# A three-layer graph convolution in split fp32: padding dropped from the third column chunk, the start, the short block and the preparation re-ordered, W3's tiles loaded one chunk later

## What was changed

It does these things. The third chunk is 330 columns wide instead of 336; the arrays in memory that are read by halves keep a stride of 1,360 columns for each half, and P1 and H2 have 2,708 columns without padding. Three matmuls on zeros run on TensorE before its first work. In the first chunk of pass 1 there are four slots instead of two, and the second block's x is normalised ahead of its adj tile. The short blocks are loaded three times, side by side, so that the matmul itself gives the repeated rows, and the zeroing and the copies behind it are gone. GpSimd's preparation of w2's operands loads and stores two operands with one DMA, and waits for the drain of the second product instead of the third. W3's tiles are loaded in the third chunk of w2 instead of the second. The last output tile but one is stored by SyncE's queue instead of ScalarE's. The diff, without context lines and without a few hunks that only follow from the others:

```diff
@@ -26 +26 @@
-WIDTH = (512, 512, 336)
+WIDTH = (512, 512, 330)
@@ -30 +30 @@
-NP = 2 * HALF
+STRIDE = 1360
@@ -44,0 +45 @@
@@ -45,0 +47 @@
+RING0 = 4
...
@@ -100 +104 @@
-    def tile(self, kind, ring):
+    def tile(self, kind, ring, loads=1):
@@ -107,0 +112,2 @@
+        j.loads = loads
+        j.raw_count = (before.raw_count if before else 0) + 16 * loads
@@ -181,2 +187,2 @@
-    tiles, steps, raws, slots, used = [], [], 0, 0, 0
-    raw_user, slot_user, raw_counts = [None] * RAW1, [None] * RING1, [0] * RAW1
+    tiles, steps, raws, used = [], [], 0, 0
+    raw_user, slot_user, raw_counts = [None] * RAW1, [None] * RING0, [0] * RAW1
@@ -214,0 +221 @@
+            second = take_x(b) if c == 0 and n == 1 else None
@@ -217,0 +225,3 @@
+            if second:
+                j.partner = second
+                steps.append(("cut", j))
@@ -219,3 +229,2 @@
-            j.slot = slots
-            slots += 1
-            user = slot_user[j.slot % RING1]
+            j.slot = n % (RING1 if c else RING0)
+            user = slot_user[j.slot]
@@ -223 +232 @@
-            slot_user[j.slot % RING1] = j
+            slot_user[j.slot] = j
@@ -227,2 +236,2 @@
-            steps.append(("cut", j))
-            if c == 0:
+            if c == 0 and n != 1:
+                steps.append(("cut", j))
@@ -230,0 +240,2 @@
+            elif c > 0:
+                steps.append(("cut", j))
@@ -303 +314 @@
-            t = p.tile("h1", True)
+            t = p.tile("h1", True, 3 if b == SHORT else 1)
@@ -421,2 +432,2 @@
-                if c == 1 and 0 < part < 5:
-                    extra = [lambda k=k: load_w3(k) for k in (2 * part - 2, 2 * part - 1)]
+                if c == 2 and part < 4:
+                    extra = [lambda k=k: load_w3(k) for k in (2 * part, 2 * part + 1)]
@@ -444 +455 @@
-        if part == 2:
+        if part == 1:
@@ -536 +547 @@
-                t = p.tile("w3", True)
+                t = p.tile("w3", True, 3 if b == SHORT else 1)
...
@@ -672,0 +684 @@
+    slots0 = place("slots0", [P, RING0 - RING1, 2, 2, BANK], F32R, after_still + 4 * H)
@@ -700,0 +713,6 @@
+    def slot1(j, part, a, c):
+        if j.slot < RING1:
+            return slots1[:, j.slot, part, a, 0:WIDTH[c]]
+        return slots0[:, j.slot - RING1, part, a, 0:WIDTH[c]]
@@ -704,0 +723,3 @@
+        return slice(half * STRIDE + START[c], half * STRIDE + START[c] + WIDTH[c])
+    def nodes(half, c):
...
@@ -792 +810 @@
-            return min(P, NP - b * P)
+            return min(P, N - b * P)
@@ -810 +828 @@
-                w = block_width(j.block)
+                w = REP if j.block == SHORT else P
@@ -846 +864 @@
-                    sp.wait_ge(rep_zeroed, 1)
+                    sp.wait_ge(warmed, 3)
@@ -924,3 +942,4 @@
-                    sp.dma_start(raw[:, r, :].rearrange("p (k i) -> p k i", k=KF)[:, :, 0:w],
-                                 P1[:, :, j.block * P:j.block * P + w].rearrange("k p i -> p k i")) \
-                        .then_inc(raw_in[r], 16)
+                    for i in range(j.loads):
+                        sp.dma_start(raw[:, r, :].rearrange("p (k i) -> p k i", k=KF)[:, :, i * STEP:i * STEP + w],
+                                     P1[:, :, j.block * P:j.block * P + w].rearrange("k p i -> p k i")) \
+                            .then_inc(raw_in[r], 16)
...
@@ -980,2 +1000,2 @@
-                    i = {S2: 2, S3: 1, S1: 0, X22: 3}[j.part]
-                    sp.wait_ge(prep_out[i], 16 * (KF + j.chunk * KF + j.pair + 1))
+                    i = {S2: 3, S3: 1, S1: 0, X22: 2}[j.part]
+                    sp.wait_ge(prep_out[i // 2 * 2], 16 * (KF + j.chunk * KF + j.pair + 1))
@@ -996,0 +1017,3 @@
+            g = pass3_groups[-1]
+            sp.wait_ge(drained, g.free_drained - 1)
+            sp.dma_start(outT[0:P, columns(1, g.chunk)], e(0, g.chunk)).then_inc(e_stored[0], 16)
@@ -1024 +1047 @@
-                    elif n + 2 <= SHORT:
+                    elif n > 1 and n + 2 <= SHORT:
@@ -1026 +1049 @@
-                    if n + 1 <= SHORT:
+                    if n != 1 and n + 1 <= SHORT:
@@ -1033,0 +1057 @@
+                    act.wait_ge(group_done, 8)
@@ -1046 +1070 @@
-                    act.copy(slots1[:, j.slot % RING1, 0, a, 0:w], raw1[:, j.raw % RAW1, a, 0:w]) \
+                    act.copy(slot1(j, 0, a, j.chunk), raw1[:, j.raw % RAW1, a, 0:w]) \
...
@@ -1049,0 +1074,2 @@
+                        centre(2)
+                        root(3)
@@ -1052 +1078 @@
-                act.wait_ge(raw_in[j.raw % RAW], 16 * (j.raw // RAW + 1))
+                act.wait_ge(raw_in[j.raw % RAW], j.raw_count)
...
@@ -1144,6 +1169,0 @@
-                elif kind == "short":
-                    g, number = a
-                    wide, told = (rep2, rep2_in) if g.phase == "h1" else (rep3, rep3_in)
-                    act.wait_ge(drained, number)
-                    for r in (1, 2):
-                        act.dma_start(wide[r * STEP:r * STEP + TAIL, :], wide[0:TAIL, :]).then_inc(told, 16)
@@ -1151,0 +1172 @@
+                    act.wait_ge(drained, g.free_drained)
@@ -1153,2 +1173,0 @@
-                        act.wait_ge(rep2_zeroed, 1)
-                        act.wait_ge(rep2_in, 32)
@@ -1157,2 +1175,0 @@
-                        act.wait_ge(rep3_zeroed, 1)
-                        act.wait_ge(rep3_in, 32)
...
@@ -1210,0 +1228,2 @@
+                        if g is pass3_groups[-1] and m == 0:
+                            continue
@@ -1255 +1274,2 @@
-                elif j.kind == "x" and j.q > 0 or j.kind == "adj" and j.partner:
+                    inverse(1)
+                elif j.kind == "x" and j.q > 1 or j.kind == "adj" and j.partner:
@@ -1257 +1277 @@
-                    if j.kind == "adj" or j.block == SHORT:
+                    if n > 1 and (j.kind == "adj" or j.block == SHORT):
@@ -1286 +1305,0 @@
-                    s = j.slot % RING1
@@ -1288,4 +1307,3 @@
-                    dve.tensor_tensor(slots1[:, s, 1, a, 0:w], raw1[:, j.raw % RAW1, a, 0:w],
-                                      slots1[:, s, 0, a, 0:w].bitcast(F32), ALU.subtract).then_inc(lo1_done, 1)
-                    if j.a == 1:
-                        inverse(1)
+                    dve.tensor_tensor(slot1(j, 1, a, j.chunk), raw1[:, j.raw % RAW1, a, 0:w],
+                                      slot1(j, 0, a, j.chunk).bitcast(F32), ALU.subtract).then_inc(lo1_done, 1)
+                    if j.chunk == 0 and j.n == 1:
@@ -1292,0 +1311,2 @@
+                        inverse(2)
+                        statistics(3)
...
@@ -1353 +1371 @@
-                        dve.tensor_tensor(rep2[0:TAIL, cols], ps[0:TAIL, g.banks[half], :], b1_rows[0:TAIL, cols],
+                        dve.tensor_tensor(rep2[0:REP, cols], ps[0:REP, g.banks[half], :], b1_rows[0:REP, cols],
@@ -1357,2 +1374,0 @@
-                    dve.memset(rep3[:, :], 0.0).then_inc(rep3_zeroed, 1)
-                    dve.wait_ge(rep3_zeroed, 1)
...
@@ -1472,0 +1489,2 @@
+                else:
+                    pool.wait_ge(lo1_done, xs1[i].ready)
...
@@ -1560,2 +1579,4 @@
-                for i, (k, a) in enumerate(((q, 0), (q, 1), (KF + q, 0), (KF + q, 1))):
-                    prep_load(i, P2[k, :, columns(a, c)], prep[:, i, 0:w])
+                for i in range(2):
+                    pool.wait_ge(prep_out[2 * i + 1], state["out"][2 * i + 1])
+                    prep_load(2 * i, P2[i * KF + q, :, :].rearrange("p (a n) -> p a n", a=2)[:, :, within(c)],
+                              prep[:, 2 * i:2 * i + 2, 0:w])
@@ -1565 +1585,0 @@
-                pool.wait_ge(prep_in[1], state["in"][1])
...
@@ -1574 +1591,2 @@
-                pool.wait_ge(prep_in[2], state["in"][2])
+                pool.wait_ge(prep_done, n + 2)
+                prep_store(0, T2[0:2, q, :, within(c)].rearrange("s p n -> p s n"), prep[:, 0:2, 0:w])
@@ -1577 +1594,0 @@
-                prep_store(2, T2[2, q, :, within(c)], y22)
@@ -1579 +1596 @@
-                prep_store(3, T2[3, q, :, within(c)], y21)
+                prep_store(2, T2[2:4, q, :, within(c)].rearrange("s p n -> p s n"), prep[:, 2:4, 0:w])
@@ -1634,0 +1652,5 @@
+            pe.wait_ge(rep_zeroed, 1)
+            for n in range(3):
+                pe.matmul(ps[:, 7, :], rep[:, 0:P], rep[:, :], start=True, stop=True).then_inc(warmed, 1)
...
@@ -1657 +1678 @@
-                                   slots1[:, s, 0, a, 0:w], slots1[:, s, 1, a, 0:w], start=j.n == 0)
+                                   slot1(j, 0, a, c), slot1(j, 1, a, c), start=j.n == 0)
@@ -1808 +1829,4 @@
-    wide = ((0, 0), (0, NP - N))
+    def halves(a):
+        return np.pad(a.reshape(len(a), 2, HALF), ((0, 0), (0, 0), (0, STRIDE - HALF))).reshape(len(a), 2 * STRIDE)
...
@@ -1816 +1840 @@
-    outT = nc.dram_tensor("outT", (F, NP), F32, kind="ExternalOutput").ap()
+    outT = nc.dram_tensor("outT", (F, 2 * STRIDE), F32, kind="ExternalOutput").ap()
@@ -1818,2 +1842,2 @@
```

(49 more changed lines are left out.)

## What the kernel has to compute

```python
h = maximum(layernorm(x), 0)              # x: 2708 x 512
h = relu(adj @ (h @ W1) + b1)             # adj: 2708 x 2708, W1: 512 x 1024
h = relu(adj @ (h @ W2) + b2)             # W2: 1024 x 1024
x = x + (adj @ (h @ W3) + b3)             # W3: 1024 x 512
```

## Where the time went without the edit

| what | before |
|---|---|
| time, median of 3 runs | 1619.76 us (1619.72 to 1619.9) |
| the profiled execution's own time | 1619.01 us |
| its span in the profile | 1617.2 us |
| TensorE busy | 1588.9 us, 98% |
| VectorE busy | 872.4 us, 54% |
| ScalarE busy | 607.4 us, 38% |
| GpSimd busy | 472.1 us, 29% |
| matmuls | 7,668, of them 2,204 on 336 columns |
| mean granted TensorE clock | 0.995 |
| share of the chain that ended last: TensorE | 86% |

### Its profile

How to read it: one execution, slowest core, us unless ns; L and a number is a source line. 1 busy time by engine, 2 the same in 40 slices (tenths; PEclk the granted TensorE clock), 3 DMA queues, 4 the chain that set the end, 5 groups by cost and what they waited for, 6 DMA issues and landing times.

```text
span 1617.2 us, 20980 instructions
## 1 busy us (share of the span) xinstructions
PE 1588.9 (98%) x7668; PEld 1369.2 (85%) x7668; DVE 872.4 (54%) x1360; ACT 607.4 (38%) x1073; POOL 472.1 (29%) x464
## 2 busy tenths in 40 slices
PE   7999999999999999999999999999999999999998
PEld 5788889988889898989898989887898887888898
DVE  8874433246553444434564445765554538766756
ACT  4442222233433332323232332543435435444444
POOL 6643654426655000000000015363602313201302
PEclk9999999999999999999999999999999999999999
DMA  8766666735477554445455568897754336787866
GB/s 275 235 197 227 215 209 201 216 120 179 149 238 226 158 152 149 138 119 148 136 173 159 173 191 298 288 308 251 240 172 122 92 88 190 249 249 220 252 193 192
DMA packets 199724, 314.87 MB, mean 195 GB/s; under 512 B 20784, under 2 KB 92808, under 8 KB 199620
## 3 DMA queue, kind: packets, MB, share of 16 engines
q1 hardware_dynamic: 163564, 230.48, 47.4%
q0 software_dynamic: 13760, 46.74, 8.7%
q10 hardware_dynamic: 22296, 36.30, 6.4%
HBM read 223.48 MB, written 89.72 MB: 194 GB/s over the span
## 4 chain that ended last, share of the span: by engine, by line
PE 86%; DMA 5%; DVE 3%; POOL 3%; issue 1%; ACT 1%; ACTq 0%; SPq 0%; POOLq 0%; DVEq 0%
PE ps L1630 28%; PE ps L1631 28%; PE ps L1632 28%; DMA prep<-P 3%; DMA T<-prep 1%; PE ps L1714 1%; POOL T L1530 1%; DVE ring L1297 1%; POOL prep L1569 1%; POOL prep L1576 1%; DMA raw<-W 1%; POOL prep L1573 1%; DVE still L1273 0%; DVE parts L1444 0%; PE ps L1659 0%
## 5 line engine op out<-in xcount | busy, mean ns | idle before, releaser
L1297 DVE TENSOR_TENSOR ring<-raw,ring 128x512 fp32r<-128x512 f32 (+2 forms) x594 | 424.0, 725 | 472.6 <-ACT ring L1071 470.1
L1071 ACT CAST ring<-raw 128x512 fp32r<-128x512 f32 (+2 forms) x594 | 337.8, 575 | 599.9 <-PE ps L1632 476.2
L1630 PE MATMUL ps<-slots,still 128*128 128x512 f32 (+1 forms) x504 | 186.2, 369 | 15.8 <-DVE still L1273 15.8
L1631 PE MATMUL ps<-slots,still 128*128 128x512 f32 (+1 forms) x504 | 185.6, 368 | 0.0
L1632 PE MATMUL ps<-slots,still 128*128 128x512 f32 (+1 forms) x504 | 185.4, 368 | 0.0
L1630 PE MATMUL ps<-ring,even 128*128 128x512 f32 (+1 forms) x480 | 175.0, 364 | 0.0
L1631 PE MATMUL ps<-ring,even 128*128 128x512 f32 (+1 forms) x480 | 174.9, 364 | 0.0
L1632 PE MATMUL ps<-ring,even 128*128 128x512 f32 (+1 forms) x480 | 174.9, 364 | 0.0
L1526 POOL DMA_DIRECT2D prep<-P x48 | 25.8, 540 | 492.8 <-DMA P<-U 438.4
L1288 DVE TENSOR_TENSOR slots<-raw,slots 128x1024 fp32r<-128x1024 f32 (+2 forms) x64 | 82.7, 1292 | 139.8 <-ACT slots L1046 139.4
L1630 PE MATMUL ps<-ring,S 128*128 128x512 f32 (+1 forms) x420 | 154.2, 367 | 2.6 <-DVE ring L1297 2.4
(11 more groups left out here) (153 smaller groups left out, 2867.2 us busy)
## 6 DMA issues: line engine op xcount, KB each, us to landing
raw<-TS SPq DMA_DIRECT2D x160, 256.0 KB, 2.9
raw<-adjT SPq DMA_DIRECT2D x138, 256.0 KB, 3.0
raw<-adjT SPq DMA_DIRECT2D x41, 512.0 KB, 4.5
TS<-made SPq DMA_DIRECT2D x20, 1024.0 KB, 6.6
raw<-TS SPq DMA_DIRECT2D x80, 168.0 KB, 2.4
raw<-HS SPq DMA_DIRECT2D x50, 256.0 KB, 2.7
raw<-P SPq DMA_DIRECT2D x45, 256.0 KB, 3.5
raw<-adjT SPq DMA_DIRECT2D x68, 168.0 KB, 2.7
```

What stands on the lines that cost most here:

```text
L1071: act.copy(hi, src).then_inc(hi_done, 1)
L1297: dve.tensor_tensor(lo, src, hi.bitcast(F32), ALU.subtract).then_inc(lo_done, 1)
L1630: pe.matmul(out, st_hi, mv_hi, start=start, stop=False)
L1631: pe.matmul(out, st_hi, mv_lo, start=False, stop=False)
```

## Forecast, written ahead of the run

TensorE was taken to bound the kernel, waiting only 23.8 us in all. Columns 5.5, start 9, w2 6.5, w3 to pass 3 3 and last store 0.5 sum to 24.5 us, or 1595.3; predicted 1595 us, range 1589 to 1605.

## On the chip

The edit hardly moved the run time (-0.19%).

The change takes 1616.62 us (median of 20 runs) beside 1619.91 us for the kernel before, measured again in the same rounds. The ratio is 0.9981 with a 95% interval of 0.9973 to 0.9988: about 3 us faster, where 24.5 were forecast. One of the 20 runs of the kernel before took 4128.52 us; it does not move the median. The profiled execution took 1616.07 us, with a span of 1614.3 us.

The account below looks back on a forecast made before the run.

Parts of the forecast that it names:

- four slots let VectorE run ahead: First chunk of pass 1: removes the wait where the short tile is cut in between; with the new order, 6 of 7.3 us.
- Some of the waits may return elsewhere: Caveat on the 24.5 us sum, without place or size; set beside the remark that some restarts gain more.
- Columns: Narrow matmuls: 0.42 ns per column, six columns fewer in 2,204 matmuls, gives 5.5 us.
- Start: First waits on VectorE: new order and four slots save 6 us, fewer half-clock restarts and warming matmuls 3 more; 9 us.
- w2: Waits on a cut and a drain: earlier start, half the DMAs, W3's tiles moved save 5 us, clock 1.5; 6.5 us.
- half the DMAs: Preparation of w2's operands: with an earlier start and W3's tiles moved, takes 5 of 5.6 us of waits.
- w3 to pass 3: The 2.4 us wait on a cut stands behind the short block's zeroing and copies; with the half clock, 3 us.
- The last store: End of the kernel: the last store's earlier issue gives 0.5 us.
- The other side: Less regular transfers and crowded short matmuls make about 200 third-chunk tiles 0.15 us late: 30 us back, 1625; slower 0.02.

## Looking back

### Why the prediction was wrong

The forecast was 1595 us, 24.5 us under the kernel before; the change measured 1616.62, about 3 us under it. The gains it named are mostly there. What it lacked is a new loss of 16 us that the change makes in pass 1. Without it the time lies in the predicted range of 1589 to 1605 us.

**The main cause, a slot collision at the chunk boundaries of pass 1.** Before, the slots were counted on through all 63 tiles, and as a chunk has 21, the tile that ends a chunk and the tile that begins the next had different slots of the two. The change numbers the slots anew in each chunk, by the tile's place, which its diff shows (`j.slot = n % (RING1 if c else RING0)`) and the list of its parts leaves out. The last tile's place is 20, which gives slot 0 with four slots and with two; the next chunk's first tile has slot 0 as well. So that first tile can be cut only when the last matmul of the chunk is done, and TensorE waits for ScalarE's cut and VectorE's rest: 2.45 us, then again 2.46 us for the second tile, whose cut waits behind the delayed drains, with the half clock after both. The two boundaries lose 8.8 and 7.5 us, where the kernel before loses nothing. With the slots counted on by one per chunk, which keeps the two tiles' slots apart, and nothing else altered, the changed kernel took 1601.45 us (ratio to the kernel before 0.989, against 0.9981); the restart put alone into the kernel before made it 1638.78 us beside 1619.33. The prediction's step that failed is its reading of the slots, "four slots let VectorE run ahead": it read the diff for how many slots there are and not for which tile each slot held last, and so its sum puts the new numbering at nothing, where it cost 16 us. "Some of the waits may return elsewhere" names neither this place nor this size.

**Columns, 5.5 us forecast for six columns fewer in each narrow matmul.** Right: the 2,204 narrow matmuls at their mean spacing went from 338.4 to 332.1 us, 6.3 us.

**Start, 9 us forecast: the second x tile is cut earlier, four slots let VectorE run ahead, and warming matmuls raise the clock.** Nearly right, 7.6 us. The first product starts 1.0 us sooner, so the 8.5 us before it weren't all unavoidable, and from its second matmul on it runs at the full spacing, behind the warming matmuls. The wait of 3.8 us in the middle of the first chunk is gone in this profile; with W3's tiles moved back, and with single transfers, the early start and the slots apart, some 1 us of it stands there. The wait before it shrank only from 3.5 us to 0.9 and 2.3 us.

**w2, 6.5 us forecast.** Mis-sized: 2.6 us. Three causes were taken together, the earlier start of GpSimd's preparation, its merged transfers and W3's tiles in another chunk. The old waits of 3.0 us in the second chunk and 2.6 us in the third are gone, but new ones came: 1.4 and 2.5 us in the first chunk and 0.5 us in the second. Moving W3's tiles back to the second chunk left the time where it was (ratio 0.998 against 0.9981), so that step of the forecast is wrong beside the new preparation. The earlier start is what helps: with single transfers and the slots apart the kernel took 0.9932 of the time before with the late start, and 0.9851 with the early one. For "half the DMAs" the runs point to the opposite sign: with the slots apart and the early start the ratio is 0.989 with merged transfers and 0.9851 with single ones. The merged transfers hold two buffers each, and in the second chunk's preparation the loads of the next step went out 17.9 to 19.3 us after the last ones, beside 15.4 to 17.2 us. By what way this makes TensorE wait is not shown. The Trainium skill, in DMA: Bandwidth & Descriptors, Rules for kernel authors, advises to coalesce many small transfers and says that under 64 KB one mostly pays overhead. Here the single ones of the wide chunks were 256 KB already. The Trainium skill, in Perfetto Trace Analysis, DMA Optimizations, says that splitting DMAs may let some start sooner, and names DMA engines that are generally idle as the case for it. Here the kernel with the split transfers was the faster at a DMA share of 0.84.

Two things stay open in w2. With the single transfers and the late start of the kernel before, but all else of the change and the slots apart, the kernel lost 13.7 us to waits and half clock there, the kernel before 7.6 us; W3's tiles stand in another chunk in the two, but whether the late start and W3's place work on each other wasn't tried. And the intervals of merged and single transfers (0.9868 to 0.9912 and 0.9834 to 0.9869) touch, and the first stores moved behind the third subtraction with the merging, so neither the size of that effect, some 6 us by the medians' ratios and 3 by the time that the first two chunks of w2 took (157.4 and 154.5 us), nor its cause is well known.

**w3 to pass 3, 3 us forecast for short blocks without zeroing and copies.** Right in size, 3.2 us in the traces. The wait of 2.4 us on a cut became one of 1.2 us, without the half clock after it; so the copies were at most a part of its cause, and no run isolated it.

**The last store, 0.5 us forecast.** From the last matmul's start to the end of the span it was 4.7 us before and 4.6 us after: nothing in this pair of profiles. But in the profiles of all four other kernels that issue this store from SyncE it was 3.3 to 3.4 us, as the last two stores landed 1.2 to 1.4 us sooner there with the same issue times. So it can be worth 1.3 us; why the changed kernel's own profile lacks it is open.

**The other side.** The strongest way to a slower kernel named transfers of 330 columns and an unpadded P1, with the triple short loads and W3's tiles. The runs give it no weight: with all of them kept and only the slots apart, the kernel stands 18 us under the one before.

### What to carry to other kernels

Where a ring of buffers is renumbered, write down for each place which tile held it last, above all where one loop's last tile meets the next loop's first; 21 tiles in a ring of two end in one slot and begin again in the other when they are counted on, and meet in the same slot when the numbers start anew. An engine that has been idle for a long time and is then released by the last instruction of another stage (22 us here) is a sign to look for. And of a change that bundles several parts, give each its own price: here one line cost 15 us and took back most of the 18 that the others had earned.

### What the runs showed of the hardware

330 columns do not have one spacing. In the changed kernel the third chunk of pass 1, once its waits were over, ran at 0.150 us from start to start; with the slots apart, where no wait broke that chunk, the same matmuls ran at 0.1533 us from end to end, the spacing of 336 columns. A wait does not settle it: with W3's tiles moved back the chunk began with nearly the same waits (four, 3.4 us) and ran at 0.1533 us. TensorE's timelines of the first two of these kernels, 27 matmuls each (4.05 us and 4.14 us), both at a granted clock of 1.00:

```profile
299.73 0.31 PE L1647 MATMUL ps<-slots,still 128*128 128x330 f32 x1
...
303.78 0.31 PE L1647 MATMUL ps<-slots,still 128*128 128x330 f32 x1
```

```profile
299.69 0.32 PE L1647 MATMUL ps<-slots,still 128*128 128x330 f32 x1
...
303.83 0.32 PE L1647 MATMUL ps<-slots,still 128*128 128x330 f32 x1
```

In pass 3 the kernel with the slots apart shows both, and goes from 0.1533 to 0.150 us at a wait of 0.5 us at 1557.7 us. Over the whole kernel this is the difference between 332.1 us and 333.2 us for the narrow matmuls; why there are two spacings the runs don't say.

The page TensorE: Matmul & The Clock Gate of the Trainium skill, section Wait — 56ns, not 53.3ns?, gives N / 2.4 GHz and about 2.5 ns between back-to-back matmuls, and 215.7 ns for 512 columns. The trace does not agree: in this kernel, where every matmul loads its own weights in split fp32, it is 226.7 ns in the kernel before and after, and that is the figure to reckon with here.

The three warming matmuls, on plain fp32 zeros (six instructions in the trace), kept TensorE busy from 1.46 us for 4.9 us. After a pause of 1.06 us the first product then ran at 0.227 us from its second matmul on, where the kernel before started its first eight 0.43 us apart, the spacing of the lower level. The rows of the granted clock say 1.00 for that stretch of the kernel before (8.5 to 11.6 us), so at the start the spacing tells it and they don't.

Not every wait of 2.5 us was followed by the half clock. After the one of 2.45 us at 132.33 us, seven matmuls started 0.4 us apart or more; after this one of 2.48 us in w2, with the granted clock at 1.00 from 1076 to 1078 us, none did. Why, the runs don't say:

```profile
1075.75 0.47 PE L1647 MATMUL ps<-ring,W2c 128*128 128x512 f32 x1 [2.48 <-DVE spill L1468]
1076.06 0.40 PE L1648 MATMUL ps<-ring,W2c 128*128 128x512 f32 x1
1076.29 0.39 PE L1649 MATMUL ps<-ring,W2c 128*128 128x512 f32 x1
```
